# Head attention normalised after the value products, by reciprocals spread into rows over DMA; GpSimd rounds the last results, and the second key projection moves to slot 12

### Which function is being tuned?

```python
# layer 0, four heads of 64
qkv = xt @ Wp.T + bp                       # xt: tokens x channels
q, k, v = split(qkv per head)
attn = softmax(q k^T * 64**-0.5)           # over the keys
res = (attn @ v) @ Wo.T + bo + xt
# layer 1, one head of 256
h = group_norm(res, 8 groups) * norm_w + norm_b
q, k, v = qkv_w @ h
attn = softmax(q^T k * 256**-0.5)
out = res + proj_w @ (attn @ v) + proj_b
```

### Which lines change?

For the heads, GpSimd no longer multiplies each 128x1024 tile of exponentials. VectorE takes the four reciprocals of a unit in one instruction, SyncE writes them to a row in DRAM in two transfers and reads the row back into 64 partitions, and GpSimd multiplies the unit's finished 64x512 result by it. The value bias goes into the output bias through a small product (`bo`) in the prologue. GpSimd also makes the high part of `O1a` and `O1b` (it was ScalarE's) and the stages `m0`, `m1` (they were VectorE's); ScalarE's part in `h0`, `h1` stays. `K1` goes from slot 19 to 12, `Q1` from 18 to 17, `g0`, `g1` one slot later; `G2` moves to slot 18, behind its scores. Tiles of layer 1 are still multiplied as before. In the prologue, transposes of the weights are done on fp32r words.

```diff
     BODY: (0, None,
-        {0: "K0", 1: "Q0", 7: "Va", 9: "Vb", 15: "W0", 16: "W1", 18: "Q1", 19: "K1", 22: "g0", 23: "g1", 26: "va", 30: "vb"},
-        {17: "G1", 19: "G2"},
-        {9: ["O1a"], 13: ["O1b"], 15: ["VS"], 17: ["s0"], 18: ["s1"], 19: ["m0", "h0"], 20: ["m1", "h1"], 34: ["y0"], 37: ["y1"], 38: ["O0"]}),
+        {0: "K0", 1: "Q0", 7: "Va", 9: "Vb", 12: "K1", 15: "W0", 16: "W1", 17: "Q1", 23: "g0", 24: "g1", 26: "va", 30: "vb"},
+        {17: "G1", 18: "G2"},
+        {10: ["O1a"], 14: ["O1b"], 15: ["VS"], 17: ["s0", "s1"], 18: ["m0"], 19: ["h0"], 20: ["m1", "h1"], 34: ["y0"], 37: ["y1"], 38: ["O0"]}),
     LAST: (0, (12, 14),
-        {14: "W0", 15: "W1", 18: "g0", 19: "g1", 20: "va", 22: "vb"},
-        {16: "G1", 17: "G2"},
-        {10: ["O1a"], 13: ["O1b"], 16: ["s0", "s1"], 17: ["m0", "m1", "h0", "h1"]}),
+        {15: "W0", 16: "W1", 19: "g0", 20: "g1", 21: "va", 23: "vb"},
+        {17: "G1", 18: "G2"},
+        {11: ["O1a"], 14: ["O1b"], 17: ["s0", "s1"], 18: ["m0", "h0", "m1", "h1"]}),
 }
 
 def norm_tiles(kind, s, late):
 
     if late:
-        return [t for t in softmax_tiles(kind, s) if t[1] == IT - 1]
-    if s == 0:
-        return [] if kind == PRO else [(*t, 0) for t in NEXT_TILES[-2:]]
-    return [t for t in softmax_tiles(kind, s - 1) if t[1] != IT - 1]
+        return [t for t in softmax_tiles(kind, s) if t[0][0] == "L" and t[1] == IT - 1]
+    return [t for t in softmax_tiles(kind, s - 1) if t[0][0] == "L" and t[1] != IT - 1] if s else []
+
+
+def rden_units(kind, s=None):
+
+    if s is None:
+        return [r for k in range(len(SLOTS[kind])) for r in rden_units(kind, k)]
+    return [(t[0], t[2]) for t in softmax_tiles(kind, s) if t[0][0] == "H" and t[1] == IT - 1]
...
         def buf(unit, it):
             return unit[2] * IT + it
+
+        def row_of(kind, u):
+
+            if u[2] == 1:
+                return rden_row[:, :]
+            if u in (("H", 3, 0), ("H", 0, 0)):
+                return v1_lo[:, 0:HALF // C, :].rearrange("p a c -> p (a c)").bitcast(F32)
+            return q_st[:, 1, 0:HALF].bitcast(F32)
+
+        def row_rows(u):
+
...
+            def spread_row(u, gen=0, reuse=None):
+
+                sp.wait_ge(rden_unit, at.of("rden_unit", (u, gen)))
+                row, cols = rows[u[2]].rearrange("(t p) -> p t", p=P), u[2] * IT
+                sp.dma_start(row[:, 0:2], rden[:, cols:cols + 2], allow_slow_non_contiguous=True).then_inc(row_sent, 16)
+                if reuse:
+                    sp.wait_ge(S[reuse[0]], at.of(*reuse))
+                sp.dma_start(row[:, 2:4], rden[:, cols + 2:cols + 4], allow_slow_non_contiguous=True).then_inc(row_sent, 16)
+                sp.wait_ge(row_sent, 32 * at.of("rden_unit", (u, gen)))
+                part = row_rows(u)
+                sp.dma_start(row_of(kind, u)[part, :], rows[u[2]:u[2] + 1].to_broadcast([part.stop - part.start, HALF])
+                             ).then_inc(row_back[u[2]], 16)
...
+            elif kind == BODY:
+                duplicate_k(0)
+                stack_q(0)
+                spread_row(H30)
+                load_residual(n)
+                spread_row(H31, reuse=("o_scaled", H21))
+                spread_row(H00, reuse=("o_scaled", H30))
+                duplicate_k(1)
+                spread_row(H01, reuse=("o_scaled", H31))
+                stack_q(1)
+                spread_row(H10)
+                if another:
+                    sp.wait_ge(split_lo, at.of("split_lo", "h1"))
+                    load_x(image, 0)
+                spread_row(H11, reuse=("o_scaled", H01))
+                spread_row(H20, reuse=("o_scaled", H10))
+                if another:
+                    sp.wait_ge(split_lo, at.of("split_lo", "y0"))
+                    load_x(image, 1)
+                store(L1_UNITS[0])
+                spread_row(H21, 1, reuse=("o_scaled", H11))
+                store(L1_UNITS[1])
+            else:
+                spread_row(H30)
...
@@ -596,6 +674,16 @@
 
             def stat(name):
 
+                if name == "bo":
+
+                    pe.wait_ge(vec_loaded, 10 * 16)
+                    pe.wait_ge(lo_done, at.of("lo_done", "w2"))
+                    for m in range(CC):
+                        last = products(acc[1][:, m:m + 1], [
+                            (w[:, cc, m * P:(m + 1) * P].bitcast(F32), bias0[:, 2, cc:cc + 1])
+                            for cc in range(CC) for w in (wo_hi, wo_lo)])
+                    last.then_inc(stat_full, 1)
+                    return
...
-                    pe.wait_ge(norm_done, at.of_tile("norm_done", (u, IT - 1, 0)))
+                    if u[0] == "L":
+                        pe.wait_ge(norm_done, at.of("norm_done", (u, IT - 1, 0)))
+                    else:
+                        pe.wait_ge(exp_done, at.of_tile("exp_done", (u, IT - 1, 0)))
                 for u, jt in jts(slots, s):
 
                     i = ORDER["t_full"][kind].index((u, jt))
...
                 todo = value_slots(slots, s)
                 if todo[:1] == [s - LAG]:
                     values(s - LAG)
-                if sl["stat"]:
-                    stat(sl["stat"])
                 if sl["tile"]:
                     transposes(s)
+                if sl["stat"] and sl["stat"] != "G2":
+                    stat(sl["stat"])
                 rest = [v for v in todo if v != s - LAG]
                 for v in rest[:-1]:
                     values(v)
@@ -680,6 +771,8 @@
                     filler(sl["fill"])
                 if sl["score"]:
                     scores(sl["score"])
+                if sl["stat"] == "G2":
+                    stat("G2")
                 for v in rest[-1:]:
                     values(v)
 
...
@@ -778,12 +869,12 @@
                 elif name[0] == "O":
 
                     if name == "O0":
-                        act.wait_ge(acc_done, at.of("acc_done", ("H", 1, 1)))
+                        act.wait_ge(o_scaled, at.of("o_scaled", ("H", 1, 1)))
                         if kind == BODY:
 
                             act.wait_ge(ring_full, at.of("ring_full", (L1_UNITS[1], IT - 1, 0)))
                     else:
-                        act.wait_ge(acc_done, at.of("acc_done", ("H", 3, "ab".index(name[2]))))
+                        return
                     pair, cols = attention_part(name)
...
                     lower(v_st[:, HEADS - 1, :, D:2 * D], stage, v_st[:, HEADS - 1, :, 0:D]).then_inc(v3_lo, 1)
-                elif name in ("m0", "m1"):
-                    cc = int(name[1])
-                    if cc == 1:
-                        if kind == BODY:
-                            dve.wait_ge(q_moved[1], projections(kind, n) * Q_COPIES * 16)
-                    else:
-                        dve.wait_ge(affine_done, at.of("affine_done", "affine"))
-
-                    nc.vector.tensor_scalar(stage_of(f"h{cc}"), resid[:, cc, :], ga[:, cc:cc + 1], gb[:, cc:cc + 1],
-                                            ALU.mult, ALU.add).then_inc(h_done, 1)
...
-                    nc.vector.scalar_tensor_tensor(o, acc[c][0:D, :], bias0[rows, 2, h // 2:h // 2 + 1], o,
-                                                   ALU.add, ALU.add).then_inc(acc_done, 1)
+                    nc.vector.tensor_tensor(o, acc[c][0:D, :], o, ALU.add).then_inc(acc_done, 1)
                 else:
 
                     dve.wait_ge(pv_done, at.of("pv_done", (u, JT - 1)))
...
             def reciprocal(tile):
                 b = buf(*tile[:2])
-                dve.wait_ge(exp_done, at.of_tile("exp_done", tile))
+                dve.wait_ge(exp_done, at.of("exp_done", tile))
+                if tile[1] == 0:
+
+                    name = f"row_back{tile[0][2]}"
+                    rows_before = [r for r in ORDER[name][kind] if r[1] == 0]
+                    dve.wait_ge(S[name], 16 * at.of(name, rows_before[-1]))
                 nc.vector.reciprocal(rden[:, b:b + 1], den[:, b:b + 1]).then_inc(rden_done, 1)
 
...
@@ -989,6 +1081,14 @@
                     task(name)
                 for tile in norm_tiles(kind, s, True):
                     reciprocal(tile)
+                if sl["stat"] == "G2":
+                    take_stat("G2")
+                for u, gen in rden_units(kind, s):
+                    cols = slice(buf(u, 0), buf(u, 0) + IT)
+                    dve.wait_ge(exp_done, at.of("exp_done", (u, IT - 1, gen)))
+                    if kind != PRO or u not in (("H", 0, 0), ("H", 0, 1)):
+                        dve.wait_ge(row_back[u[2]], 16 * (at.of(f"row_back{u[2]}", (u, gen)) - 1))
+                    nc.vector.reciprocal(rden[:, cols], den[:, cols]).then_inc(rden_unit, 1)
 
 
...
                                    pattern=[[GSIZE, P // GSIZE], [0, GSIZE]], channel_multiplier=-1).then_inc(const_made, 1)
+            behind = (split_lo, at.base("split_lo")) if kind != PRO else None
+            halves = kind != PRO and {BODY: False, LAST: False}[kind]
+
+            def full_width():
+
```

(128 more changed lines are left out.)

17 lines of the change are left out of this document (7 added, 10 removed).

### What did one profiled run look like?

The page is one execution under the profiler, slowest core; times in us unless marked ns, Lnnn a source line. Parts: engine busy times, 40 slices in busy tenths (PEclk is TensorE's granted clock), DMA queues, the critical chain, the costliest instruction groups (busy, mean ns, idle before and its releaser), DMA issues.

```text
span 2864.4 us, 41207 instructions
## 1 busy us (share of the span) xinstructions
PE 2741.9 (96%) x15460; PEld 2267.8 (79%) x15460; DVE 2002.7 (70%) x3128; ACT 1815.0 (63%) x3147; POOL 1463.7 (51%) x825
## 2 busy tenths in 40 slices
PE   6899999999999999999999999999999999999978
PEld 5678878787887878878888787887878888788867
DVE  3786776867768686775867767677686867758653
ACT  3775765756667575665757657566675756657553
POOL 2664544545455454554545555454554545545442
PEclk9999999999999999999999999999999999999999
DMA  3220212202121021211202122021210212112000
GB/s 94 48 58 23 63 41 57 54 16 56 41 70 41 16 58 39 71 41 36 57 26 63 41 57 55 16 56 41 70 41 16 56 41 70 41 33 58 15 30 15
DMA packets 45815, 130.60 MB, mean 46 GB/s; under 512 B 8752, under 2 KB 10800, under 8 KB 45616
## 3 DMA queue, kind: packets, MB, share of 16 engines
q1 hardware_dynamic: 45616, 127.96, 17.4%
HBM read 35.66 MB, written 16.78 MB: 18 GB/s over the span
## 4 chain that ended last, share of the span: by engine, by line
PE 73%; DVE 8%; POOL 7%; DMA 5%; ACT 4%; issue 3%; SPq 2%; DVEq 0%; POOLq 0%; ACTq 0%
PE ring L474 41%; PE acc L474 13%; PE tbank L622 10%; PE acc L656 5%; PE acc L654 4%; POOL probs L1014 4%; POOL chan_lo L1036 3%; DVE pt_lo L853 2%; DMA q_st<-o_f 2%; DVE negmax L956 2%; DMA k_ll<-k_ll 2%; DVE k_ll L856 1%; ACT k_hh L693 1%; SPq L389 1%; DVE o_f L943 1%
## 5 line engine op out<-in xcount | busy, mean ns | idle before, releaser
L1014 POOL TENSOR_TENSOR probs<-probs,rden 128x1024 f32<-128x1024 f32 x640 | 1214.6, 1905 | 1201.7 <-DVE rden L962 1201.7
L693 ACT ACTIVATE pt_hi<-tbank 128x512 fp32r<-128x512 f32 x1280 | 697.9, 597 | 568.7 <-PE tbank L622 558.8
L853 DVE TENSOR_TENSOR pt_lo<-tbank,pt_hi 128x512 fp32r<-128x512 f32 x1280 | 819.7, 682 | 242.8 <-ACT pt_hi L693 238.1
L956 DVE TENSOR_REDUCE negmax<-ring 128x1 f32<-128x1024 f32 x640 | 777.6, 1215 | 147.4 <-PE ring L474 144.8
L701 ACT ACTIVATE probs<-ring,negmax 128x1024 f32<-128x1024 f32 x640 | 717.5, 1121 | 156.5 <-DVE negmax L956 152.0
L622 PEld LDWEIGHTS tbank<-ident_word,probs_word 128*128 128x128 f32 x5120 | 504.6, 140 | 159.0 <-DVE pt_lo L853 59.4
L622 PE MATMUL tbank<-ident_word,probs_word 128*128 128x128 f32 x5120 | 538.3, 245 | 35.8 <-DVE pt_lo L853 21.5
L474 PE MATMUL ring<-k_hh,q_st 128*128 128x512 f32 x1024 | 433.9, 424 | 14.3 <-DMA q_st<-o_f 7.1
L474 PE MATMUL ring<-k_ll,q_st 128*128 128x512 f32 x1024 | 404.0, 395 | 0.0
L656 PE MATMUL acc<-pt_lo,v_st 128*128 128x512 f32 x1024 | 402.0, 393 | 0.0
L654 PE MATMUL acc<-pt_hi,v_st 128*128 128x512 f32 x1024 | 401.0, 392 | 0.0
(11 more groups left out here) (106 smaller groups left out, 3532.5 us busy)
## 6 DMA issues: line engine op xcount, KB each, us to landing
k_hh<-k_hh SPq DMA_DIRECT2D x96, 256.0 KB, 2.9
k_ll<-k_ll SPq DMA_DIRECT2D x96, 256.0 KB, 4.3
resid<-in_x_dram SPq DMA_DIRECT2D x32, 512.0 KB, 4.8
out_dram<-resid SPq DMA_DIRECT2D x64, 256.0 KB, 2.2
x_stage<-in_x_dram SPq DMA_DIRECT2D x31, 512.0 KB, 4.1
q_st<-q_st SPq DMA_DIRECT2D x32, 256.0 KB, 4.0
q_st<-o_f SPq DMA_DIRECT2D x32, 256.0 KB, 4.6
q_st<-x_stage SPq DMA_DIRECT2D x32, 256.0 KB, 3.3
```

Source lines behind the costliest of these rows:

```text
L693: return nc.scalar.activation(dst, src, ACT.Identity, **kw)
L853: return nc.vector.tensor_tensor(dst, src, hi.bitcast(F32), ALU.subtract)
L956: nc.vector.tensor_reduce(negmax[:, b:b + 1], ring[at.ring_buffer(tile)][:, :], axis=AX.X, op=ALU.max, negate=True).then_inc(max_done, 1)
L1014: pool.tensor_tensor(probs[:, b, :], probs[:, b, :], rden[:, b:b + 1].to_broadcast([P, HW]), ALU.mult).then_inc(norm_done, 1)
```

### How fast was the old version?

| what | before |
|---|---|
| measured, median of 3 runs | 2866.54 us (2866.26 to 2867.35) |
| profiled execution: its time, its span | 2866.12 us, 2864.4 us |
| TensorE (PE) matmul busy | 2741.9 us, 96% |
| VectorE (DVE), ScalarE (ACT), GpSimd (POOL) busy | 2002.7, 1815.0, 1463.7 us |
| mean granted TensorE clock | 0.991 |
| PE waits for `chan_lo` of GpSimd | 18.1 us in 16 times, longest 8.0 |
| PE waits for `k_ll` of VectorE | 14.9 us in 15 times, longest 1.0 |
| PE waits for `probs` of GpSimd | 10.1 us in 35 times, longest 1.9 |

### Did it help?

Change in run time: +0.48%.

The changed kernel takes 2879.7 us (median of 5 runs, 2879.16 to 2880.59) against 2866.26 us before: ratio 1.0048, 95% interval 1.0036 to 1.006. It is slower by 13.4 us. The profiled execution spans 2878.8 us, 14.4 us more than before.

The account below looks back on a forecast made before the run. TensorE was taken to bound most of a pass but run dry before g0, losing about 4 us a pass; three quarters recovered, 3 us a pass or 45 us in all, gave 2822 us, range 2782 to 2862.

Parts of the forecast that it names:

- late rows, or a GpSimd chain that overruns: Reciprocal rows come late in one queue, or GpSimd overruns g0's slot: each pass loses about 1.5 us, 2889 us; slower 0.10.
- The gain per pass: Stretch from K1 to g0: three quarters of about 4 us lost a pass recovered, 3 us a pass, 45 us in all.
- The fall of TensorE's granted clock behind the start of `g0`: Clock drops to 0.66, so g0 with its scores takes 5.50 us against g1's 3.85 us: another 1.65 us lost a pass.
- The chain from K1 (the second key projection) to g0 (the first product of layer 1): From K1's low part to g0: 9.3 us holding about 7 us of TensorE work, so some 2.5 us lost a pass.
- The last image: Nothing hides the longer GpSimd chain: some 3 us lost, about what its first slots gain without the tile multiplies.
- A normalised stage on GpSimd: Stages moved from VectorE to GpSimd: priced by the nearest row, a multiply of the same size, at 1.9 us.
- Taking 512 tile multiplies off GpSimd: Removing 512 of 640 tile multiplies frees about 975 us of GpSimd, off the path because scores run six slots ahead.
- The longer GpSimd chain to g0: After the statistics, two stages and two subtractions on GpSimd take about 8.6 us and may still end close to g0.

### Why was the prediction wrong?

**The cause of the slowdown: the row writes in the DMA queue.** The forecast was 2822 us, 45 us less than before; the kernel took 2879.7 us, 13.4 us more (ratio 1.0048). Of the 58 us between, 24 are these writes, and 34 are gains that the sum had too large. Each of the 128 head units now has its 512 reciprocals written to DRAM in 4-byte pieces, through the one queue that also carries the images and the copies of K and Q. With the writes and SyncE's wait for them left out (the rows then hold a part of the input) the kernel took 2855.4 us, ratio 0.996 (0.9946 to 0.9975) to the kernel before: they cost 24 us, and without them the change would have been faster by 11 us. With only SyncE's wait for the writes to land taken away the kernel took 2877.73 us, so it is the writes that cost, by what they do to the transfers beside them: a load issued 0.93 us behind one took 11.94 us to land, where the median of such loads was 4.2 us. The 24 us lie ahead of `va` of the first image (8.0 us, where TensorE stands still once for 11.9 us), in the 14 passes between the first and the fifteenth image (12.8 us, from two passes of 179 us), and in the last image (3.8 us). In each of the two long passes one copy of Q, issued 0.51 us ahead of a write, landed after 7.6 us instead of 2.9, and TensorE waited 5.0 us for it. So the writes also delay a transfer that stands just ahead of them, which the order of the queue doesn't explain.

**The risk was seen, but at the wrong place.** The prediction named late rows, or a GpSimd chain that overruns, as the strongest way to a slower kernel, and gave slower a chance of 0.10. It asked only whether the rows come in time for GpSimd, and they nearly always do: GpSimd waits for them twice in the trace, 8.0 us in all. The longer of the two, 5.4 us, is in the last image; there the named risk came true, worth 3.8 us at most. The prediction didn't ask what else is in that queue: in the sum the writes cost nothing. The loads and copies next to them were the ones that came late. This is the step that failed.

**The gain per pass was mis-sized: forecast 3 us, measured 0.5 us, or 1.4 us without the writes** (174.1 us a pass before, 173.6 changed, 172.7 without the writes). Two terms were wrong.

- The fall of TensorE's granted clock behind the start of `g0` was counted in every pass, 1.65 us each. It had been read in one pass. In the 5 us behind the start of `g0` the kernel before has 0.66 in five of the fifteen passes and 1.00 in ten, the changed kernel 1.00 in all. So at 1.65 us each the term was worth about 8 us in all, not 25. Windows of the kernel before (stretch, length, busy of PE, PEld, DVE, ACT, POOL, then the clock):

```profile
389.82:394.82 5.00, 5.00 (x15) 3.96 (x16) 1.77 (x4) 1.59 (x3) 3.55 (x2) 0.66 0.72 197
...
1086.50:1091.50 5.00, 4.71 (x20) 3.64 (x21) 2.71 (x5) 2.43 (x4) 3.80 (x3) 1.00 0.81 210
1435.40:1440.40 5.00, 4.90 (x20) 3.73 (x21) 2.67 (x5) 2.23 (x3) 3.58 (x2) 1.00 0.76 201
```

- The chain from K1 (the second key projection) to g0 (the first product of layer 1) was taken for what holds TensorE there. In the window just ahead of g0 ScalarE was busy for 4.95 of 5 us and GpSimd for 5.00, in a row that the prediction itself showed and used only for the clock. Between the starts of the output projection and of g0 the kernel before lost 4.0 us (33.1 us for four fills of 2.83 us and seven slots of 2.54 us), the changed one, with K1 out of the stretch, still 3.4 us (32.2 us for three fills and eight slots). Moving K1 and Q1 alone, in the kernel before, made it slower, 2887.85 us; TensorE then waited 16 us more for ScalarE's squares. With GpSimd rounding the normalised channels too, so that ScalarE had 1.5 us less in that stretch, most passes of the changed kernel became about 1.5 us shorter and its time 2869.6 us. So in the changed kernel ScalarE paced the stretch; what paced it in the kernel before isn't shown.

**The last image was counted as even; it lost.** From the fifteenth image's `va` to the end the changed kernel takes 8.6 us more. 3.8 us are the row writes, which stand on the chain there. The rest, 4.7 us, stays without them: TensorE waits 9.4 us for `chan_lo` instead of 8.0, 5.0 us for `og_lo` instead of 3.6, and 2.5 us for the low part of `og` that the first scores of layer 1 now meet. A normalised stage on GpSimd took 1.20 us, not the 1.9 us taken from a neighbour.

**A small product that was left out of the sum.** The value bias's product in the prologue is 16 matmuls with one moving column each. They run from 46.31 to 49.58 us, 3.3 us of TensorE's time. In TensorE's groups from 42 to 55 us of the changed kernel:

```profile
L550 PE MATMUL acc<-bias,wo_lo 128*128 128x1 f32 x8 | 2.3, 352 | 0.0
L550 PE MATMUL acc<-bias,wo_hi 128*128 128x1 f32 x8 | 2.1, 334 | 0.0
```

Even without the writes, `va` of the first image is 5.1 us later than before; how much of it is this product wasn't measured by itself. The kernel before with only K1 and Q1 moved hasn't this product, and its `va` comes 4.8 us later too, so the product isn't shown to be the reason.

**What was right.** Taking 512 tile multiplies off GpSimd, 970 us of its work, was called off the path, and all that shows of it is that TensorE's waits for `probs`, 10.1 us in all, are gone. The longer GpSimd chain to g0 didn't overrun its slot in the passes.

**What stays open:** why the copy of Q lands late in just two of the 14 passes, six apart. In all of them the write is issued 0.51 us behind it. The long passes go when the writes go, and stay when only the wait for them goes.

### What carries over to other kernels?

A result that takes a detour through DRAM in tiny pieces is priced by the transfers it runs beside: list what is in the same queue, just ahead of it as well as behind it, and who needs those transfers next. Where a stretch looks starved on one engine, look at the busy time of all engines in the window before naming the chain, and look at several passes before multiplying a loss by their number. Here a fill moved away gave back little while ScalarE stayed nearly full.

### What did the runs show of the hardware?

The bytes didn't set the price: a row is 2 KB in 512 pieces of 4 bytes (69,629 packets fewer without the writes of 128 units, 544 each), and its writes had a median landing time of 8.3 us when SyncE didn't wait for them. In the same run copies of 256 KB landed in 2.9 to 4.7 us (medians by kind), and stores of 256 KB to DRAM in 2.4 us. The Trainium skill, page "DMA: Bandwidth & Descriptors", section Specifications, gives 512 bytes as the least transfer for line rate and says that shorter ones are done as read-modify-write; the slow landing agrees, but no run here varied the size of the pieces. Its section "Queues, rings and completion order" says that each DMA engine takes the descriptors of a ring in order; the load that took 11.94 us behind a write agrees. That order alone doesn't account for the copy of Q that was issued 0.51 us ahead of a write and still took 7.62 us.

TensorE's clock fell in the stand-still of the prologue: the granted clock was 1.00 from 101 to 104 us, 0.57 in the mean from 104 to 115 us, where TensorE did nothing, and 0.50 (the lower level, 1.2 GHz) from 115 to 119 us, where it worked again. From 100 to 120 us it was 0.66 in the changed kernel and 0.91 without the writes.
